# Attention batches as a hardware loop on every engine instead of an unrolled program

### What is the reference?

```python
mod = (silu(c) @ wmod).reshape(8, 6, 1, -1)            # sa, ca, ga, sb, cb, gb; ga and gb kept away from 0
h = layernorm(x) * (1 + ca) + sa
q, k, v = ((h @ W + bias).reshape(b, 16, 32, 1024) for W, bias in ...)
attn = softmax(einsum('bhdt,bhds->bhts', k, v) * temperature, axis=-1)
x = x + ga * einsum('bhdt,bhts->bhds', q, attn).reshape(b, t, d)
h = layernorm(x) * (1 + cb) + sb
scores = einsum('bsd,d->bs', h, w_router); top_scores, top_idx = top_k(scores, 512)
processed = gelu(h[top_idx] @ W1 + b1) @ W2 + b2
x = x + gb * (h + scatter(sigmoid(top_scores) * processed))
```

### Which lines change?

On each of the five engines, batches 0 to 6 become one loop of seven turns in the program, with `b` a register of that engine; the last batch stays written out. The bodies are the same. In them each semaphore target that holds `b` is now worked out by the engine from its register, and so are the addresses of SyncE's loads and stores of `x`, `h_rows`, `out`, `mod_rows` and `score_rows`, VectorE's column of `scores` and ScalarE's row of `mod_table`.

```diff
@@ sync
-            for b in range(B - 1):
+            with sp.Fori(0, B - 1) as b:
                 body(b, False)
             body(LAST, True)
@@ tensor
-            for b in range(B - 1):
+            with pe.Fori(0, B - 1) as b:
                 body(b, False)
             body(LAST, True)
@@ scalar
-            for b in range(B - 1):
+            with act.Fori(0, B - 1) as b:
                 body(b, False)
             body(LAST, True)
@@ vector
-            for b in range(B - 1):
+            with dve.Fori(0, B - 1) as b:
                 body(b, False)
             body(LAST, True)
@@ gpsimd
-            for b in range(B - 1):
+            with pool.Fori(0, B - 1) as b:
                 body(b, False)
             body(LAST, True)
```

### Where does the old version spend its time?

One profiled execution on the slowest core, in us unless ns is written; L12 is line 12 of the kernel. 1 busy time (PEld: TensorE's weight loads), 2 busy tenths in 40 slices (PEclk: granted clock), 3 DMA queues, 4 the chain that ended last, 5 costly groups with the idle time before them and its releaser, 6 DMA issues.

```text
span 2339.1 us, 35733 instructions
## 1 busy us (share of the span) xinstructions
PE 2260.4 (97%) x12786; PEld 882.6 (38%) x12786; DVE 1908.0 (82%) x2909; ACT 1489.3 (64%) x2622; POOL 1244.2 (53%) x1117
## 2 busy tenths in 40 slices
PE   6999999999999999999999999897979999999998
PEld 3333333333333333333333333231434444444443
DVE  5999999999999999999999999998854653563543
ACT  2888888888888888888888888777311111111110
POOL 5667766677666776667666776554522212312300
PEclk9999999999999999999999999999989999999999
DMA  7333343333333334233333333223421111111100
GB/s 240 82 73 81 77 100 69 80 93 75 88 83 77 77 82 100 67 81 89 80 84 91 73 73 87 67 55 112 134 85 50 31 56 50 51 36 50 59 19 18
DMA packets 121266, 179.81 MB, mean 77 GB/s; under 512 B 43736, under 2 KB 43736, under 8 KB 120576
## 3 DMA queue, kind: packets, MB, share of 16 engines
q1 hardware_dynamic: 111152, 152.03, 26.3%
q0 software_dynamic: 9728, 25.23, 3.5%
q10 hardware_dynamic: 208, 0.28, 0.1%
HBM read 67.18 MB, written 43.16 MB: 47 GB/s over the span
## 4 chain that ended last, share of the span: by engine, by line
PE 73%; DVE 16%; POOL 4%; ACT 2%; issue 2%; DMA 1%; SPq 0%; POOLq 0%; DVEq 0%; ACTq 0%
PE acc L620 15%; PE sc L571 15%; PE sc L758 13%; PE sc L771 13%; DVE nmax L1049 11%; PE pj L583 9%; PE pj L595 7%; ACT probs L845 2%; POOL x L1386 1%; PE sc L606 1%; DVE stats L1079 1%; DVE qn L1097 1%; DVE tie_out L99 1%; ACT room L823 1%; POOL sel_rows L123 1%
## 5 line engine op out<-in xcount | busy, mean ns | idle before, releaser
L845 ACT ACTIVATE probs<-sc,nmax 128x1024 f32<-128x1024 f32 x1024 | 1139.0, 1117 | 226.0 <-DVE nmax L1049 219.0
L1049 DVE TENSOR_REDUCE nmax<-sc 128x1 f32<-128x1024 f32 x1024 | 1215.8, 1213 | 38.4 <-PE sc L571 34.5
L620 PE MATMUL acc<-probs,qn 128*32 128x512 f32 x4136 | 552.4, 606 | 10.0 <-DVE x L1074 8.3
L583 PE MATMUL pj<-room 128*128 128x512 f16 x1500 | 386.1, 380 | 4.3 <-POOL room L1371 3.9
L935 ACT ACTIVATE probs<-sc,b_col 128x512 f32<-128x512 f32 x128 | 88.0, 688 | 470.5 <-PE sc L758 443.6
L771 PE MATMUL sc<-room,probs 128*128 128x512 f16 x1536 | 352.1, 379 | 0.0
L571 PE MATMUL sc<-stacks 128*128 128x512 f16 x1024 | 309.0, 384 | 18.4 <-ACT probs L845 17.1
L571 PE MATMUL sc<-room 128*128 128x512 f16 x1024 | 308.7, 383 | 9.3 <-ACT probs L845 7.8
L1259 DVE CAST probs<-probs 128x512 f16<-128x512 f32 x128 | 57.6, 450 | 256.5 <-ACT probs L935 210.9
L771 PEld LDWEIGHTS sc<-room,probs 128*128 128x128 f16 x1536 | 150.3, 98 | 181.2
L583 PEld LDWEIGHTS pj<-room 128*128 128x128 f16 x1500 | 145.6, 98 | 185.5 <-ACT room L816 9.6
(11 more groups left out here) (164 smaller groups left out, 2241.8 us busy)
## 6 DMA issues: line engine op xcount, KB each, us to landing
stacks<-room SPq DMA_DIRECT2D x512, 64.0 KB, 2.0
room<-room SPq DMA_DIRECT2D x508, 64.0 KB, 2.0
h_rows<-hbuf SPq DMA_DIRECT2D x132, 128.0 KB, 2.6
out<-base SPq DMA_DIRECT2D x132, 128.0 KB, 2.7
room<-in_L_attn_x SPq DMA_DIRECT2D x96, 128.0 KB, 2.8
rows<-mod_rows SPq DMA_DIRECT2D x32, 256.0 KB, 4.3
room<-in_L_ffn_W SPq DMA_DIRECT2D x8, 1024.0 KB, 5.1
probs<-in_L_wmod SPq DMA_DIRECT2D x4, 1024.0 KB, 13.5
```

The source lines that it names most:

```text
L583: mm = nc.tensor.matmul(dst, hT16[par][:, a, cc, p * P:(p + 1) * P], w[:, z, cc, :], start=(t == 0), stop=(t == len(terms) - 1))
L620: mm = nc.tensor.matmul(acc[at:at + DH, :], qn[:, (p // 2) % 2, p % 2, h2, :], probs[:, (2 * p + h2) % PROBS, half * D:(half + 1) * D], st ...
L845: nc.scalar.activation(probs[:, u % PROBS, :], slot(g, ring_at(p, h2)), ACT.Exp, bias=nmax[:, u % PROBS:u % PROBS + 1], accum_out=rsum[:, ...
L1049: nc.vector.tensor_reduce(nmax[:, u % PROBS:u % PROBS + 1], slot(g, ring_at(p, h2)), AX.X, ALU.max, negate=True).then_inc(max_done, 1)
```

### What were the times without the change?

| what | value |
|---|---|
| time, median of 3 runs | 2341.54 us (2340.8 to 2344.27) |
| time of the profiled execution | 2340.8 us |
| span of the profiled execution | 2339.1 us, 35733 instructions |
| TensorE matmul busy | 2260.4 us (97%) |
| VectorE busy | 1908.0 us (82%) |
| ScalarE busy | 1489.3 us (64%) |
| GpSimd busy | 1244.2 us (53%) |
| mean granted TensorE clock | 0.991 |

### What was expected?

The prediction took TensorE and VectorE, nearly full in the attention stage, as the bound. It summed 2,341.5 + 20 (register work) + 15 (jumps back) to about 2,376 us, expected between 2,345 and 2,450.

### What happened to the run time?

| | before | after |
|---|---|---|
| time, median | 2342.07 us | 2355.57 us |
| span of the profiled execution | 2339.1 us | 2353.4 us |
| instructions in it | 35733 | 40956 |

A forecast was written before the change was run, and what follows sets the result against it.

The forecast's parts named there:

- both of the named costs: Attention stage: exposed register work, 20 us, and jumps back, 15 us, make the kernel slower; chance of slower 0.80.
- The register work: Wait targets worked out from a loop register in seven batches: 0.7 us exposed in each of 28 groups, about 20 us.
- TensorE as the likelier place for the register work: Attention stage: register work shows on TensorE, whose weight loads idle 155 us for issue, and mostly hides before VectorE's 1,213 ns reductions.
- The jumps: Six jumps back per engine restart instruction supply: 12 us at one 2.0 us latency a turn, 24 at two; 15 taken.
- the three score slots: Ring of slots for scores in the attention stage; said to cover little of the stall at a jump back.
- Engines stall at the same time: At each jump back the engines were said to stall at about the same time; part of the 15 us estimate.
- SyncE's addresses off the path: SyncE's load and store addresses become dynamic, 12 transfers a group; no cost, as it waits 224.4 and 209.4 us for GpSimd.

### Why the forecast had the direction right and the size wrong

**What the measured 13.5 us are.** The main cause is that the engines' instruction streams stop at each of the six jumps back of the loop. VectorE takes one row maximum for each of the 1,024 units of scores, and in the traces each can be compared with the same one before: at the start of the last batch they lag by 13.6 us, and 8.3 of these arise at the six jumps. TensorE's branch takes 3.6 to 4.1 us (at the second turn 4.1, of which 1.7 are idle), and VectorE's next instruction comes 2.8 us after its branch. With the same loop and a prefetch hint for the jump, TensorE's branch took 0.35 us, the six turns cost 0.25 us together and the kernel 2348.35 us instead of 2355.57; with the batches written out but every wait target still worked out from a register, it took 2345.61. Another 4.3 us build up inside the seven batches, 0.3 to 0.8 in each; 3.5 and 4.4 us of this stay in these two kernels, so it goes with the register work. The last 1.1 us was there before any engine reached the loop, and is no cost of it. Behind the seven looped batches the trace shows the written-out batch 2.5 us shorter and the feed-forward stage 3.1 us longer.

**Slower, and through both of the named costs: right.** The forecast was 2,376 us, 34 us slower, of which 20 us for register work and 15 us for the jumps; measured are 13.5 us in all, under half.

**The register work: the step that failed, by its size.** The forecast took 0.7 us for each group of 256 tokens as exposed, 20 us in all. Measured are 4.3 us over 28 groups, 0.15 us each. Nothing stood behind the 0.7 us: it was set with no row of a sequencer's instruction. A register operation takes 32 ns on TensorE and 40 ns on VectorE, and most of this hides behind work already issued: TensorE's 1,372 take 44 us, and none of it shows. The Trainium skill says in "Advanced Engine Details and Errata", Sequencer Loop, that other engine instructions can be read and queued while the sequencer's own code executes; these 44 us agree with it. The same page of the Trainium skill gives, in Clock Domains, 1.2 GHz for the sequencers of the other four engines and 0.96 GHz for VectorE's, a ratio of 1.25; 40 ns against TensorE's 32 is the same ratio, while ScalarE's operations take 35.

**TensorE as the likelier place for the register work: wrong.** It was named because its weight loads idled 155 us for "issue" and 224 us for a score slot. With only TensorE on the loop, the time inside the batches changed by -0.09 us; with the other four on it, by 4.40. The 155 us of "issue" idle time did not grow either (154.9 after). It was no sign of a sequencer short of time. Of the others, ScalarE's register work alone cost 0.23 us a batch, and VectorE's alone nothing (the row maxima even gained 0.18); the rest of the 0.6 us a batch is open.

**The jumps: the right mechanism, 1.8 times too dear, and as near as that partly by luck.** Six turns were taken at 15 us from the 2.0 us of a small transfer, a stand-in. The stop itself is longer, 2.5 to 4.1 us on every engine, but at the second turn TensorE works off what it has issued for 2.8 us of it; on average 1.4 us a turn is left, 8.3 in all. So two misses went against each other: the stop was taken too short, and its cover too small, as the forecast counted only the three score slots as a buffer and the issued matmuls are another.

**Engines stall at the same time: right.** The turns cost 7.9 us with TensorE's jumps alone, 5.2 with the other four's, and 8.3 with all. Mending TensorE alone would have brought back 3.1 us of 8.3.

**SyncE's addresses off the path: not contradicted.** Its two waits for GpSimd stay as long (218.3 and 203.0 us in 1,100 us, where before they were 224.4 and 209.4). What the register work of SyncE and GpSimd costs was not measured by itself.

### What carries over to other kernels?

A hardware loop with a body as long as this one (about 196 us a turn; shorter ones were not run) costs a stop of every engine's instruction stream at each jump back, here 2.5 to 4.1 us; what stands open of it is what the bottleneck's issued work does not cover, 1.4 us a turn here. So long turns make it cheap, and a prefetch hint for the branch took the cost of the six turns from 8.3 us to 0.25, though one stop of 2.7 us then came just behind the loop. Price register work by the sequencer's own rows (32 to 40 ns) and count only what no running instruction covers. Where several engines stop at once, mending one shows little: find the next latest, as the releaser in the profile may name an engine that had long been done.

### What did the runs show of the hardware that was not expected?

**The recorded duration of a branch is not the stop.** VectorE's taken branch is recorded with 72 ns and the next instruction of its sequencer starts 2.8 us later, while the engine only finishes what was issued; TensorE's is recorded with the whole 3.6 to 4.1 us. Only the gap to the sequencer's next instruction compares the engines.

**What happens behind the seven looped batches moves the total by up to 3 us either way.** Some 63 us into the feed-forward stage TensorE pauses for gathered rows. Before, then with the change:

```profile
1713.90 1.12 PE L684 MATMUL pj<-ident,stacks 128*128 128x128 f32 x4 [11.75 <-DMA stacks<-h_rows,kept_i]
```

```profile
1727.81 1.11 PE L684 MATMUL pj<-ident,stacks 128*128 128x128 f32 x4 [14.49 <-DMA stacks<-h_rows,kept_i]
```

This stage ran 3.1 us longer with the change, and 2.7 of them are this longer pause. In the pause the granted clock falls to its lower level (1.2 GHz). The kernel before, then the kernel with ScalarE's register work alone, whose work up to the pause was 3.04 us later than before and behind it 5.57:

```profile
1700.00:1720.00 20.00, 8.25 (x31) 3.73 (x30) 2.49 (x7) 1.62 (x3) 7.75 (x8) 0.66 0.53 149
1720.00:1740.00 20.00, 20.00 (x100) 9.91 (x99) 10.59 (x20) 3.85 (x6) 0.00 (x0) 1.00 0.01 1
```

```profile
1700.00:1720.00 20.00, 6.69 (x31) 3.31 (x29) 4.73 (x9) 2.24 (x4) 7.74 (x8) 0.69 0.62 181
1720.00:1740.00 20.00, 20.00 (x90) 9.40 (x88) 5.80 (x10) 4.09 (x7) 0.00 (x0) 0.89 0.01 3
```

In the second, TensorE is as busy from 1,720 us on, but at a mean clock of 0.89 and with 90 matmuls for 100. Of its 2.5 us the pause, 13.31 us long, makes 1.6, and 1.0 comes behind it, where the clock is low. With the change only 0.3 us comes behind the pause, with the clock low for 17.1 us for 13.7. Why the pause differs from kernel to kernel (11.1 to 14.5 us) was not tested.

In the last batch of the attention stage it was the other way round: it ran 2.5 us shorter with the change. Of this 0.9 us lie around 1,452 to 1,455 us, where the granted clock was 0.50 of full speed before and not lowered with the change, and 1.4 us at one place where VectorE counts ties, mostly in this instruction, before and then with the change:

```profile
1535.86 1.41 DVE L99 SCALAR_TENSOR_TENSOR tie_out<-srow,s,earlier 128x128 bf16<-128x128 f32 x1
```

```profile
1548.32 0.35 DVE L99 SCALAR_TENSOR_TENSOR tie_out<-srow,s,earlier 128x128 bf16<-128x128 f32 x1
```

It took 0.35 us in all five kernels that have VectorE's register work and 1.41 to 1.42 us in the three that have not; the cause is open. Such shifts come near the whole effect of the register work, so the account by row maxima, and not the total alone, carries the reading of the small experiments.
